# Weights loaded as f32 pieces and cast on the engines, first block turned on TensorE

**Trace summary.** One profiled execution on the slowest core, in us unless ns is written; L12 is line 12 of the kernel. 1 busy time (PEld: TensorE's weight loads), 2 busy tenths in 40 slices (PEclk: granted clock), 3 DMA queues, 4 the chain that ended last, 5 costly groups with the idle time before them and its releaser, 6 DMA issues.

```text
span 846.5 us, 17570 instructions; the slowest of 8 cores (828.1 to 846.5 us)
## 1 busy us (share of the span) xinstructions
PE 723.8 (86%) x5872; PEld 480.9 (57%) x5872; DVE 585.9 (69%) x1512; ACT 397.9 (47%) x878; POOL 209.4 (25%) x189
## 2 busy tenths in 40 slices
PE   2876919998876987999899989799999979999996
PEld 0332407566655766767676767577676755444432
DVE  0350206578876887887788788878888868887775
ACT  0011203555565656645555564674656653532322
POOL 2310101113431363332034130404413212410100
PEclk9987968899988999999999999999999999999999
DMA  8999997344426333334433331125126348277863
GB/s 162 149 149 156 168 146 176 84 62 69 65 44 133 39 70 89 74 63 64 93 59 52 70 95 52 48 67 92 23 39 151 125 69 219 52 215 204 196 180 138
DMA packets 120110, 88.88 MB, mean 105 GB/s; under 512 B 70366, under 2 KB 107797, under 8 KB 118870
## 3 DMA queue, kind: packets, MB, share of 16 engines
q1 hardware_dynamic: 88998, 56.26, 27.9%
q0 software_dynamic: 28720, 27.31, 23.4%
q10 hardware_dynamic: 2304, 4.20, 1.4%
HBM read 79.38 MB, written 18.89 MB: 116 GB/s over the span
## 4 chain that ended last, share of the span: by engine, by line
PE 58%; DMA 17%; DVE 12%; issue 6%; ACT 3%; POOL 2%; SPq 1%; DVEq 0%; ACTq 0%; POOLq 0%
PE ps L858 14%; PE ps L902 8%; PE ps L1483 7%; PE ps L1537 7%; DMA wk_sb<-wk 6%; DMA w_sb<-w 5%; DMA h<-xn 3%; PE ps L1255 2%; DVE E L1042 2%; PE ps L1219 2%; PE ps L646 2%; PE ps L1366 1%; PE ps L1078 1%; PE ps L1345 1%; PE ps L1151 1%
## 5 line engine op out<-in xcount | busy, mean ns | idle before, releaser
L1197 POOL TENSOR_TENSOR eb<-vtm 128x1024 bf16<-128x1024 bf16 x16 | 34.9, 2178 | 165.3 <-ACT vtm L369 107.9
L858 PE MATMUL ps<-h,wv_sb 128*128 128x256 bf16 x512 | 70.3, 278 | 0.3 <-ACT X L1323 0.2
L858 PE MATMUL ps<-h,wk_sb 128*128 128x256 bf16 x512 | 70.0, 286 | 0.3 <-DVE X L1320 0.3
L858 PE MATMUL ps<-h,wq_sb 128*128 128x256 bf16 x512 | 68.6, 274 | 0.3 <-DVE y L1241 0.3
L1483 PE MATMUL ps<-wk_sb,ofm 128*128 128x512 bf16 x256 | 60.1, 385 | 2.7 <-DMA ofm<-o_d 2.7
L1203 POOL TENSOR_SCALAR vbs<-vtm,gt 128x256 bf16<-128x256 bf16 x64 | 62.3, 985 | 0.0
L1537 PE MATMUL ps<-wq_sb,h 128*128 128x512 bf16 x256 | 60.7, 380 | 0.0
L858 PEld LDWEIGHTS ps<-h,wk_sb 128*128 128x128 bf16 x512 | 51.2, 103 | 9.4 <-issue 0.5
L858 PEld LDWEIGHTS ps<-h,wq_sb 128*128 128x128 bf16 x512 | 49.2, 98 | 12.2 <-issue 3.1
L1042 DVE TENSOR_TENSOR E<-Qc,cb_sb 128x512 bf16<-128x512 bf16 x96 | 47.2, 491 | 10.2 <-DVE Qc L1093 0.5
L858 PEld LDWEIGHTS ps<-h,wv_sb 128*128 128x128 bf16 x512 | 48.5, 99 | 7.6 <-issue 0.8
(11 more groups left out here) (217 smaller groups left out, 1777.6 us busy)
## 6 DMA issues: line engine op xcount, KB each, us to landing
xs<-x SPq DMA_DIRECT2D x16, 512.0 KB, 5.5
mst<-wmod POOLq DMA_DIRECT2D x16, 512.0 KB, 6.3
xf<-x SPq DMA_DIRECT2D x16, 512.0 KB, 4.6
out<-xf SPq DMA_DIRECT2D x16, 512.0 KB, 2.9
o_d<-ob ACTq DMA_DIRECT2D x16, 256.0 KB, 2.7
w_sb<-w POOLq DMA_DIRECT2D x4, 512.0 KB, 10.7
w1t_sb<-w1t POOLq DMA_DIRECT2D x8, 256.0 KB, 7.8
w_sb<-w POOLq DMA_DIRECT2D x2, 1024.0 KB, 16.3
```

The source lines that it names most:

```text
L858: (lambda e, g=g: e.matmul(bk[:, 256 * i:256 * (i + 1)], wt[:, 2048 * p + 256 * g + 128 * i:2048 * p + 256 * g + 128 * (i + 1)], hv[:, 256 ...
L1197: et = yield st("gpsimd", vts + ef + [vz], [lambda e: e.tensor_tensor(eb[:], vp[:], vt[:], ALU.subtract)], 2100)
```

**Old kernel.**

- time, median of 3 runs: 856.1 us (853.14 to 857.73)
- time of the profiled execution: 848.06 us
- span of its slowest core (of 828.1 to 846.5): 846.5 us
- TensorE busy: 723.8 us, 86%
- VectorE / ScalarE / GpSimd busy: 69% / 47% / 25%
- GpSimd's queue (casting loads): 27.31 MB, 23.4% of 16 transfer engines' span
- the hardware queue of SyncE and ScalarE: 56.26 MB, 27.9%

**Task.**

```python
mod = silu(c) @ wmod                       # six rows: sa, ca, ga, sb, cb, gb
h = layernorm(x) * (1 + ca) + sa
q, k, v = [silu(causal_conv4(h @ W)) for W in (Wq, Wk, Wv)]
o = delta_rule(l2norm(q), l2norm(k), v, sigmoid(h @ Wb))    # chunks of 32, a running state
o = gate * o + (1 - gate) * mix(v, short_fir(v), long_fir(v))
x = x + ga * (rmsnorm(o) @ Wo)
h = layernorm(x) * (1 + cb) + sb
x = x + gb * tanh(h @ W1 @ W2 @ W3 + bias)
```

**Patch.** All large weights are loaded by SyncE's queue as plain f32 pieces of 512 KB into staging buffers, and VectorE or ScalarE (whichever the scheduler's model finds free) casts each piece into its place. The early pieces (W2, W1, W3, sa, ca) use seven buffers that the first block needs later (`hb`, `kst`, `zb`); wk, wq and wv use four quarters of `w1t_sb`, once the first weight product has read it. Whoever first writes those buffers waits for the last cast. The first block's x is turned by TensorE into PSUM and scaled on the way to `hb`; later blocks keep the transposing transfer. Loads of x get a generator of their own, consts are issued after the first four pieces, and several waits for the end of the store of `w123` become waits for its last matmul. Three modelled durations change, so the order of instructions elsewhere can change too.

```diff
+BY_DMA = 1
-                        None, 1, first, sm, nbytes / 330.0)
+                        None, 1, first, sm, nbytes / (240.0 if eng == "gpsimd" else 330.0))
             def loads():
-                def load(n, out, src, nb, after=()):
-                    t = yield dma("gpsimd", s_pool[n], list(after) + [flight[0]],
-                                  [lambda e: e.dma_start(out, src)], nb, 1e5)
+                early = [b[:, 0:2048].bitcast(F32) for b in hb + kst + [zb[k] for k in KINDS]]
+                late = [w1t_sb[:, 2048 * i:2048 * (i + 1)].bitcast(F32) for i in range(4)]
+                def load(out, src, nb, bufs, after=(), late_after=()):
+                    i = turn % len(bufs)
+                    turn += 1
+                    stage = bufs[i]
...
+                    t = yield dma("sync", s_stage[base + i], list(after) + used.get(base + i, []),
+                                  [lambda e: e.dma_start(view, src)], nb, 100)
+                    t = yield either([t] + list(late_after), [lambda e: e.tensor_copy(out, view)], 830,
+                                     [lambda e: e.copy(out, view)], 1050, 200)
+                    used[base + i] = [t]
                     return t
...
+                for n in range(2):
+                    post("x", n, (yield dma("sync", s_x[n], [], [lambda e: e.dma_start(xs[n][:], x_r[n, :, :])], 5e5, 100)))
...
+                post("early", [t for i in range(len(early)) for t in used[i]])
+                w12_mm = yield Need(("w12_mm",))
+                for k, dst in (("k", wk_sb), ("q", wq_sb), ("v", wv_sb)):
+                    row_used = [(yield Need(("row_mm", "qv".index(k), 1)))] if k != "k" else []
+                    for p in range(4):
+                        toks = []
+                        for j in (2 * p, 2 * p + 1):
+                            cs = slice(1024 * j, 1024 * (j + 1))
+                            toks.append((yield from load(dst[:, cs], din["w" + k][:, cs], 5e5, late, [w12_mm], row_used)))
+                        post("w" + k, p, toks)
             def ln():
-                    for i in range(2):
+                    for i in range(2 if b >= BY_DMA else 0):
                         u = yield dma("sync", s_h[2 * (b % 2) + i], [ap[i]] + hfree, [lambda e, i=i: e.dma_start(
...
+                            mm = yield st("tensor", ap, lambda bk, q4=q4: [
+                                (lambda e, g=g, i=i: e.transpose(
+                                    bview(bk)[:, 256 * (g % 4) + 128 * i:256 * (g % 4) + 128 * (i + 1)],
+                                    xn[i][:, 128 * g:128 * (g + 1)], eye))
+                                for g in range(4 * q4, 4 * q4 + 4) for i in range(2)], 8 * mmw(128), 500, ring=ring)
...
-                        src.unsqueeze(2).broadcast_to([128, 4, 4, 32]), mb, ALU.mult)], 425, 800)
+                        src.unsqueeze(2).broadcast_to([128, 4, 4, 32]), mb, ALU.mult)], 480, 800)
```

More of the change, by code:

```diff
@@ L460, in build_nc @@
         s_fl = sem("s_fir")
-        s_pool = {n: sem("s_" + n) for n in ("wbgl", "w20", "w21", "w22", "w23", "w1a0", "w1a1", "w1a2", "w1a3",
-                                             "w1b0", "w1b1", "w1b2", "w1b3", "w3a", "w3b", "sa", "ca",
-                                             "wk0", "wk1", "wq0", "wq1", "wv0", "wv1")}
+        s_wb = sem("s_wbgl")
+        s_stage = [sem("s_stage%d" % i) for i in range(11)]
         s_x = [sem("s_x%d" % i) for i in range(2)]
@@ L505, in loads @@
             def loads():
[L506 to L513, removed]
@@ L514, in loads @@
-                flight = [None] * 4
-                def load(n, out, src, nb, after=()):
-                    t = yield dma("gpsimd", s_pool[n], list(after) + [flight[0]],
-                                  [lambda e: e.dma_start(out, src)], nb, 1e5)
-                    flight[:] = flight[1:] + [t]
-                    return t
-                post("wbgl", (yield from load("wbgl", wbgl[:], din["wbgl"][:, :], 8e4)))
+                post("wbgl", (yield dma("gpsimd", s_wb, [], [lambda e: e.dma_start(wbgl[:], din["wbgl"][:, :])], 8e4, 1e5)))
@@ new lines, in loads @@
+                early = [b[:, 0:2048].bitcast(F32) for b in hb + kst + [zb[k] for k in KINDS]]
+                late = [w1t_sb[:, 2048 * i:2048 * (i + 1)].bitcast(F32) for i in range(4)]
+                turn = 0
+                used = {}
+                def load(out, src, nb, bufs, after=(), late_after=()):
+                    nonlocal turn
+                    toks = []
+                    i = turn % len(bufs)
+                    turn += 1
+                    stage = bufs[i]
+                    view = stage.rearrange("p (g f) -> p g f", g=out.shape[1]) if len(out.shape) == 3 else stage
+                    base = 0 if bufs is early else len(early)
+                    t = yield dma("sync", s_stage[base + i], list(after) + used.get(base + i, []),
[3 more added lines that the diff above has]
+                    used[base + i] = [t]
+                    return t
@@ new lines, in loads @@
+                for i in range(4):
+                    toks = []
+                    for g in (2 * i, 2 * i + 1):
+                        toks.append((yield from load(w2v[:, g, :], d8("w2")[:, g, :], 5e5, early)))
+                    gs = slice(2 * i, 2 * i + 2)
+                    toks.append((yield from load(w1v[:, gs, 0:512], d8("w1t")[:, gs, 0:512], 5e5, early)))
+                    post("w12", 0, i, toks)
+                    if i == 0:
+                        tok = yield dma("sync", s_c, [], [
+                            lambda e: e.dma_start(cb[:], din["cb"][:, :]),
+                            lambda e: e.dma_start(cf[:], din["cf"][:, :]),
+                            lambda e: e.dma_start(small[:], din["small"][:, :]),
+                            lambda e: e.dma_start(convw[:], din["convw"][:, :]),
+                            lambda e: e.dma_start(ccol[:], din["ccol"][:, :]),
+                        ], 5e5, 1e6)
+                        post("consts", tok)
@@ L523, in loads @@
                 for i in range(4):
                     gs = slice(2 * i, 2 * i + 2)
[L525 to L535, removed]
@@ L536, in loads @@
-                for i in range(2):
[L537 to L543, removed]
+                    post("w12", 1, i, [(yield from load(w1v[:, gs, 512:1024], d8("w1t")[:, gs, 512:1024], 5e5, early))])
@@ new lines, in loads @@
+                for n in range(2):
+                    post("x", n, (yield dma("sync", s_x[n], [], [lambda e: e.dma_start(xs[n][:], x_r[n, :, :])], 5e5, 100)))
+                for half, name in enumerate(("w3a", "w3b")):
+                    toks = []
+                    fs = slice(512 * half, 512 * (half + 1))
+                    for i in range(4):
+                        gs = slice(2 * i, 2 * i + 2)
+                        toks.append((yield from load(w3v[:, gs, fs], d8("w3")[:, gs, fs], 5e5, early)))
+                    post(name, toks)
@@ new lines, in loads @@
+                for v, (name, dst) in enumerate((("sa", wq_sb), ("ca", wv_sb))):
+                    toks = []
+                    for g in range(8):
+                        toks.append((yield from load(dst[:, 1024 * g:1024 * (g + 1)], wmod_v[:, g, v, :], 5e5, early)))
+                    post(name, toks)
+                post("early", [t for i in range(len(early)) for t in used[i]])
+                turn = 0
+                w12_mm = yield Need(("w12_mm",))
+                for k, dst in (("k", wk_sb), ("q", wq_sb), ("v", wv_sb)):
+                    row_used = [(yield Need(("row_mm", "qv".index(k), 1)))] if k != "k" else []
+                    for p in range(4):
+                        toks = []
+                        for j in (2 * p, 2 * p + 1):
+                            cs = slice(1024 * j, 1024 * (j + 1))
+                            toks.append((yield from load(dst[:, cs], din["w" + k][:, cs], 5e5, late, [w12_mm], row_used)))
+                        post("w" + k, p, toks)
@@ L545, in setup @@
+                post("late", [t for i in range(len(late)) for t in used[len(early) + i]])
             def setup():
@@ L561, in setup @@
                     post("cdiag", k, t)
-                    t = yield st("vector", [], [lambda e, k=k: e.memset(
+                    early = yield Need(("early",))
+                    t = yield st("vector", early, [lambda e, k=k: e.memset(
                         zb[k][:].rearrange("p (m t) -> p m t", m=8)[:, :, 0:4], 0.0)], 150)
@@ L575, in setup @@
                 post("sdiag", t)
-                t = yield st("gpsimd", [pro_done], [lambda e: e.memset(vtm[2][:], 0.0)], 2000)
+                late = yield Need(("late",))
+                t = yield st("gpsimd", [pro_done] + late, [lambda e: e.memset(vtm[2][:], 0.0)], 2000)
                 post("vtm_zero", t)
             def filters():
-                done = yield Need(("w123_done",))
+                done = yield Need(("w123_mm",))
```

(58 more changed lines are left out.)

**Estimate beforehand.** Casting loads were taken to bound the kernel until 128.6 us, TensorE afterwards. A first projection at about 94 us saves 34 us, less 5 us taken back: 856 - 29 = 827 us, range 808 to 843.

**After the run.** The kernel now needs 3.5% less time.

The changed kernel took 824.46 us (median of 4 runs, 823.74 to 827.64) against 856.15 us; the ratio is 0.9653, 95% interval 0.961 to 0.9696. The profiled execution took 824.18 us. The one of before, at 848.06 us, lies some 8 us under that kernel's median, so the two traces have only 24 us of difference to explain.

A forecast was written before the change was run, and what follows sets the result against it.

The forecast's parts named there:

- The loads bound the start, and without the cast they land in 58 to 73 us: Before the first projection: some 22 MB of weights, loaded without the transfer's cast at an estimated 300 to 380 GB/s, land in 58 to 73 us.
- The first transpose leaves the queue: Before the first projection: the first x's transpose, 19.32 us queued behind the weights, is removed from the transfer queue.
- A first projection at 94 us instead of 128.6: Start-up: with TensorE as the limit, the first projection starts at about 94 us instead of 128.6, saving 34 us.
- 5 us given back by casts and late wq and wv: First blocks: wq and wv land by some 105 us and their casts compete with the blocks, costing 5 us.
- The later order may shift a few us: After the start: the later order of instructions is woven anew, which may shift a few us either way.
- bound by bytes written, 890 us: Weight loads: the 16 transfer engines stay at 160 GB/s written, all f32 weights take 215 us, kernel some 890; chance of slower 0.06.

**Why the prediction was right, and where it was not.**

The time was right: 827 us forecast, 824.46 measured, inside 808 to 843. The path to it was only partly right, and that the number came so close is in part luck. The forecast saving was 29 us. The two traces show 20.4 (medians over cores) and 24 (slowest cores); the timed runs show 31.7, with the kernel before at 856.15 us, while it took 848.06 us in its profiled execution and 850.1 to 852.3 beside the experiments. Some 3 to 5 us of the time are a smaller spread between the cores (the slowest lay 9.3 to 10.6 us above the median core before and 6.0 in the changed kernel); no cause of that was looked for.

**The main cause.** The kernel became faster because its start became shorter: over the eight cores' traces the first projection begins at 107.1 us instead of 123.5, the first update of the recurrent state at 184.1 instead of 203.7, and the kernel ends at 816.6 instead of 837.0; from the first state update to the end nothing is gained or lost. At the first projection some 12 of the 16.4 us are a shorter way to the first block: TensorE ended the weight products and modulation rows at 107.1 us before and at 103.5 now, and from there to the first projection it took 16.5 and 4.6 us (medians). The largest single part is the turn of the first block on TensorE: with the transposing transfer put back in the changed kernel and every engine's order of all else held, the kernel ends 9.5 us later in the traces, and its time is some 11 us longer (836.03 us). The way of casting (plain f32 pieces cast by VectorE and ScalarE instead of casting transfers) is worth about 6 us in the traces and 3.5 in the times (827.96 us), again with the order held. That is not because a cast makes a transfer slower: in the kernel so changed back, the last pieces of wv are issued on GpSimd behind an operation of the gates that waits 21 us. The spans of all timed runs bear the traces out (median core: 837.0 to 838.5 us before, 816.8 changed, 826.2 without the turn, 822.7 with casting transfers). By subtraction some 5 us remain for the smaller pieces, the order and the earlier release of waits, if the parts add; this was not measured apart.

**"The loads bound the start, and without the cast they land in 58 to 73 us": wrong.** This is the step that failed. The five weights that TensorE works on before the first projection (W1, W2, W3, sa and ca, 21 of the forecast's 22 MB) landed at 85.2 us in the changed kernel, at 85.1 before, and at 85.4 with the changed kernel's pieces cast by the transfer. The forecast compared 160 GB/s written in bf16 with 382 to 437 GB/s in single slices of 0.3 us, from a stretch of 12 us whose mean was 254 GB/s. A casting load reads two bytes for each that it writes: from 52 to 100 us it read 310 GB/s of f32, and the plain loads moved 300 (306 and 275 from 16 to 52 us). The Trainium skill ("DMA: Bandwidth & Descriptors", "Where 436 GB/s comes from") puts the HBM side of one core at about 358 GB/s. The means of both ways of loading lie below that in the traces here, and neither shows the cast as the limit. TensorE's idle time in front of and inside the first weight product stayed at 19.7 us (19.6 before), and with the same pieces cast by the transfer the first projection came only 1.3 us later. The loads changed other things: the two transposing transfers, where they were put back, took 12 us from first issue to landing instead of 21, the second block's x landed at 51.0 us instead of 131.7, and the store of w123 at 111.1 instead of 128.1 (medians). What each of these is worth was not measured.

**"The first transpose leaves the queue": right in mechanism, and larger in its share than forecast.** On the slowest cores' traces TensorE's wait of 20.0 us for the first block became 5.9 us for 16 transposes on TensorE and the scaling, 14.1 of the 18.7 us saved there.

**"A first projection at 94 us instead of 128.6": mis-sized.** It came at 109.9 us on the slowest core. The terms were: start near 9 us, 12.0 measured; products 62 us, 65.3 measured (33.9 and 31.4); waits for evictions 7 us, 10.4; waits for weights inside the product, put at nothing, 3.1; modulation rows 13 us, for which 13.2 remain; turning and scaling 3 us, 5.9. The forecast of 34 us saved became 18.7.

**"5 us given back by casts and late wq and wv": not seen.** The gain at the first state update (19.6 us) was larger than at the first projection (16.4). Yet wq and wv did not land by some 105 us: they landed at 137.6 and 149.9, later than before (108.8 and 119.2). With casting transfers in the changed kernel wv landed at 161.1, the v projection began 6 us later, and the kernel ended 6 us later; so wv landed with little time to spare.

**"The later order may shift a few us": mis-sized as a bound.** With nothing but the scheduler's three modelled durations changed, the kernel before became 1.7% slower, some 14 us. In the changed kernel itself the distance from the first state update to the end stayed within 1 us of before (632.5 and 633.3 us), so it did not show in the sum.

**The rival, "bound by bytes written, 890 us": refuted.** The plain loads wrote 266 GB/s in the stretch (52 to 129 us) where 160 were written before.

**Why the turn alone does nothing.** The rest of the change without the turn, with the order held, does gain: 836.0 us, a ratio of 0.983. With the turn on TensorE as the only change, in the order of before, the first projection came 14.5 us earlier and the time stayed (ratio 1.002). VectorE then stood 13.75 us (slowest core; 12.9 to 15.1 on all) in front of a memset of 0.09 us that waits for the store of w123, which landed 14.5 us after its issue (10.7 in the changed kernel), and TensorE waited 9.0 us for an eviction behind it. In the changed kernel that memset runs at 111.3 us (median; 121.9 with the turn alone, 128.2 before) and holds VectorE for at most 2.9 us. That this hold takes the gain up to the first state update is borne out by the same kernel in a freshly woven order: there the memset stands behind the eviction and waits for nothing, and the first state update comes at 176.8 us instead of 200.6. But that kernel's time is no better either (853.97 us, ratio 1.005): at the second state update it was already 18 us behind the kernel before (237.8 us, 220.2 before). So the hold is not the whole reason why the turn alone brings nothing to the end; the rest is open.

**What to carry to other kernels.**

Compare a casting load with a plain one by the bytes it reads, not by those it writes, before expecting a gain from moving the cast to an engine. When a start-up wait is cured, look in the trace for what each in-order queue holds next (here a 0.09 us memset behind a store, and x behind weights): the next wait can take the gain, as it did here up to the first state update. Where a scheduler weaves the order from modelled durations, test parts of a change with the order recorded and replayed; three numbers in the model moved this kernel by 14 us without changing its work.

**What the runs showed of the hardware that was not expected.**

Casting transfers from HBM read f32 as fast as plain ones with all eight cores loading (slowest cores: 310 GB/s against 300 from 52 to 100 us, 306 against 275 from 16 to 52 us). Two transposing transfers of 256 KB behind loads in flight took 21 us from first issue to landing, 12 us behind smaller pieces, and 16 transposes of 128 x 128 on TensorE took 1.07 us.
